# A vision-transformer block on one core: ScalarE issues three of the five tiles of x on its own queue, and the third tile goes ahead of the attention weights

## The chip, the core and the metric

The kernel runs on one core of one Trainium2 chip. The core has five engines that run side by side, each through its own instructions in order: TensorE (PE: matmuls, with its weight loads PEld), VectorE (DVE), ScalarE (ACT), GpSimd (POOL) and SyncE (SP). They meet through semaphores. Transfers between the chip's memory and the core's buffers are issued by an engine and carried by 16 DMA engines. The metric is the device time in microseconds, the median over runs.

## What is computed

```python
h = tok(x)                                  # 16 images, 36 patches + 1 class token each: 592 tokens of 192
h = h + attn(layernorm(h))                  # linear attention with random features, 12 heads, and its own layernorm
h = h + ffn(layernorm(h))                   # 8 experts (192 -> 768 -> 192), the best 2 per token

def tok(x):
    patches = x.reshape(b, c, hp, P, wp, P).transpose(0, 2, 4, 1, 3, 5).reshape(b, hp * wp, c * P * P)
    t = jnp.einsum('bnk,dk->bnd', patches, proj_w) + proj_b
    return jnp.concatenate([cls, t], axis=1) + pos_embedding
```

All is float32. The change touches only how the inputs of the first line, and the weights of the second, arrive.

## The kernel before

The 592 tokens are padded to 640 and cut into T = 5 tiles of 128. x comes as five blocks of 128 x 768, tile by tile, into `x_sb`; `embed_sb` holds the embedding's weights, `pos_sb` the position terms. The order of the work is written out by hand: each engine has one list, and `wait_ge` puts a semaphore's wait in front of the instruction that follows.

*SP* (L328 to L373) issues nearly all transfers, in this order: the two halves of `embed_sb` with the two halves of x's tile 0 behind each (L333, L335), `pos_sb` (L336), x's tile 1 (L337), `wr` (L338, the last 64 rows of the attention weights), `wa` (L339, the first 128 rows), `ident` (L340), x's tiles 2, 3 and 4 (L341 to L343), then the weights of the output projection, the tables for routing, and the first two of eight experts (L350, L351).

*TensorE* first turns over matmuls on zeros to keep busy (L648, `keep_clock(8)`). Then it embeds the tiles: six matmuls of x against `embed_sb` (L670; each shows as two rows) and one for the positions (L674), into one of the two halves of the PSUM buffer `tokP`. Tile t waits for its x (L663); from tile 2 on it also waits until the tile two before has been copied out (L665, `h_ready`). Behind tile t, from tile 2 on, comes the turn (transposition) of the normalised tile t - 2 (L655, L656).

*ScalarE* (L456 on) starts with two casts of `wr` (L461), behind a wait for it (L459). Then, per tile, it copies the embedded tile from PSUM to `h` (L473); after tile 0 it casts `wa` (L476); and it takes the high part of each turned tile (L467, L468).

*VectorE* computes the mean and variance of each `h` tile (L1024 to L1029), normalises it to `xn1` (L1033) when POOL has supplied the inverse root `rstd` (L390), and takes the low parts of weights and turned tiles (L1040, L1047, L1062).

After the embedding come queries, keys and values, the attention, the routing of tokens to experts, 17 blocks of 128 expert rows, and for each block a scatter with addition into `out` that POOL issues (L453), one at a time (L451).

Of the kernel before, what the change touches and what calls it, by code (L numbers as in the profile page):

```python
# [31 lines left out]
D = 192  # L32
DR = D - 128
KC = PATCH * PATCH * C // 128
# [54 lines left out]
def vit_tower(nc, xT, embed_w, pos_w, ident_w, att_a, att_b, att_r, route_w, prefix_w, expert_w, empty_w, slots, out):  # L89
    ctx = ExitStack()  # L90
    with ctx:
# [6 lines left out]
        def sem(name):  # L98
            return ctx.enter_context(nc.semaphore(name))
# [88 lines left out]
        with ExitStack() as embedding:  # L188
            x_sb = embedding.enter_context(nc.sbuf_tensor("x_sb", [128, T, KC * 128], F32))
# [33 lines left out]
        x_landed = [sem(f"x_landed{t}") for t in range(T)]  # L223
        embed_landed = [sem(f"embed_landed{n}") for n in range(2)]
        first_landed = [sem(f"first_landed{n}") for n in range(2)]
# [102 lines left out]
        @block.sync  # L328
        def _(sp):

            for half in range(2):
                c, w = KC * 128 // 2, KC * D // 2
                sp.dma_start(embed_sb[:].rearrange("p c d -> p (c d)")[:, w * half:w * (half + 1)],  # L333
                             embed_w[:, w * half:w * (half + 1)]).then_inc(embed_landed[half], 16)
                sp.dma_start(x_sb[:, 0, c * half:c * (half + 1)], xT[0][:, c * half:c * (half + 1)]).then_inc(first_landed[half], 16)  # L335
            sp.dma_start(pos_sb[:], pos_w).then_inc(pos_landed, 16)  # L336
            sp.dma_start(x_sb[:, 1, :], xT[1]).then_inc(x_landed[1], 16)  # L337
            sp.dma_start(wr[:], att_r).then_inc(wr_landed, 16)  # L338
            sp.dma_start(wa[:], att_a).then_inc(wa_landed, 16)  # L339
            sp.dma_start(ident[:], ident_w).then_inc(ident_landed, 16)  # L340
            sp.dma_start(x_sb[:, 2, :], xT[2]).then_inc(x_landed[2], 16)  # L341
            sp.dma_start(x_sb[:, 3, :], xT[3]).then_inc(x_landed[3], 16)
            sp.dma_start(x_sb[:, 4, :], xT[4]).then_inc(x_landed[4], 16)  # L343
            sp.dma_start(wb[:], att_b).then_inc(wb_landed, 16)
            sp.dma_start(prefix_raw[:], prefix_w).then_inc(prefix_landed, 16)
            sp.dma_start(rc[:], route_w).then_inc(rc_landed, 16)

            def load(e):

                sp.dma_start(w_raw[e][:, W_L:W_2], expert_w[e][:, 0:2 * F]).then_inc(w_landed[e], 16)  # L350
                sp.dma_start(w2_raw[e][:, :, 1, :],  # L351
                             expert_w[e][:, 2 * F:].rearrange("p (j d) -> p j d", d=D)).then_inc(w_landed[e], 16)

            load(0)
            load(1)
            sp.dma_start(slots[128 * FIRST:, :], empty_w).then_inc(slots_cleared, 16)

            sp.wait_ge(o_turned, 4)
            sp.wait_ge(y_done, T)
            for e in range(2, E):  # L360
                load(e)
            for t in range(T):
                n = 128 if t < T - 1 else LAST
                sp.wait_ge(ve_ready[2], t + 1)
                sp.dma_start(out[128 * t:128 * t + n, :], res[0:n, t, :]).then_inc(out_started, 16)

            sp.wait_ge(tags_done, NQ)
            sp.wait_ge(scattered, 16 * 2 * T)
            for b in range(FIRST, NB):
                if b - HELD >= FIRST:  # L370
                    sp.wait_ge(out_stored, 16 * (b - HELD + 1))
                sp.dma_start(held_rows[:, b % HELD, :], slots[128 * b:128 * (b + 1), :]).then_inc(row_landed[b % HELD], 16)
            sp.wait_ge(out_stored, 16 * NB)  # L373
# [81 lines left out]

        @block.scalar  # L456
        def _(act):

            act.wait_ge(wr_landed, 16)  # L459
            for at in (0, DR):  # L460
# [19 lines left out]
            for i in range(2 * NG):  # L480
# [3 lines left out]
                c = slice(HALF * n, HALF * (n + 1))  # L484
# [72 lines left out]
            for t in range(T + 1):  # L557
# [6 lines left out]
                if t >= 1:  # L564
                    act.wait_ge(turned, T + t)
                    c = slice(128 * (t - 1), 128 * t)
# [855 lines left out]
```

## Time and profile before

| | |
|---|---|
| median of 3 runs | 186.28 us (183.38 to 186.77) |
| the profiled execution | 185.53 us |
| its span, first to last instruction | 183.6 us |
| PE busy | 163.7 us, 89% of the span |
| PEld busy | 153.8 us, 84% |
| DVE busy | 116.9 us, 64% |
| ACT busy | 98.7 us, 54% |
| POOL busy | 63.6 us, 35% |
| moved by the transfers | 21.02 MB, 114 GB/s over the span |

Times inside the execution count from the first instruction. The span does not hold what lies around it, here 1.9 us. A busy share is an average over stages with quite different limits, so the stage that a change touches has to be looked at by itself: what each engine waited for, and which wait ended last.

### The profile page before, as it was taken

Reading aid. Unit: us, or ns where it says so; the run is one execution under the profiler, and the core shown is the slowest. Engines: PE = TensorE matmul, PEld = TensorE weight load, DVE = VectorE, ACT = ScalarE, POOL = GpSimd, SP = SyncE. Lnnn points to the kernel's source line nnn. Section 1 sums busy time; section 2 is a strip of 40 time slices with the busy share of each in tenths; the row PEclk is TensorE's granted clock in tenths of the full one; section 3 lists DMA queues with packets and bytes.
Section 4 is the critical chain, followed back from the end, with each engine's and each line's share of the span. In section 5 each row is a group of like instructions: output and inputs, shape, how many; then the busy total and the mean of one; then the engine's idle time right before and its main releaser. Section 6 shows DMA issues by size and latency. Waiting matters only on the chain.

```text
span 183.6 us, 3562 instructions
## 1 busy us (share of the span) xinstructions
PE 163.7 (89%) x1226; PEld 153.8 (84%) x1226; DVE 116.9 (64%) x318; ACT 98.7 (54%) x203; POOL 63.6 (35%) x71
## 2 busy tenths in 40 slices
PE   7799999999999998799859994998899999999740
PEld 7678787999999977799759994988799999999730
DVE  1046697875667995986158987889965555566410
ACT  2052288987711355913276879594555555555400
POOL 8013138800001452157761331133333333333333
PEclk9999999999999999579978699699999999999995
DMA  5999910000000099999710720220222432222221
GB/s 185 285 390 387 475 49 0 0 5 2 4 0 4 0 332 380 370 367 377 260 30 20 180 23 2 21 21 4 43 44 44 54 51 31 27 21 21 21 25 21
DMA packets 14931, 21.02 MB, mean 114 GB/s; under 512 B 1226, under 2 KB 12570, under 8 KB 14882
## 3 DMA queue, kind: packets, MB, share of 16 engines
q1 hardware_dynamic: 12018, 18.16, 28.9%
q0 software_dynamic: 2896, 2.62, 10.2%
q8 instruction: 11, 0.18, 0.4%
q14 instruction: 6, 0.05, 0.1%
HBM read 17.70 MB, written 4.42 MB: 120 GB/s over the span
## 4 chain that ended last, share of the span: by engine, by line
PE 32%; DMA 25%; DVE 23%; issue 9%; ACT 4%; SPq 2%; POOLq 1%; POOL 1%; DVEq 0%; ACTq 0%
DMA out<-y,held_rows 21%; PE turnP L735 4%; DMA x_sb<-xT 4%; PE featP L782 4%; PE featP L879 4%; PE tokP L670 3%; PE featP L841 3%; PE featP L761 3%; DVE hl L1310 3%; DVE ew L1106 2%; DVE ew L1109 2%; ACT ew L506 2%; DVE ew L1112 1%; PE tokP L981 1%; DVE y L1317 1%
## 5 line engine op out<-in xcount | busy, mean ns | idle before, releaser
L957 PE MATMUL featP<-ew,xs 128*128 (+1 forms) x170 | 35.7, 358 | 3.8 <-issue 2.4
L981 PE MATMUL tokP<-ew,hh 128*128 (+1 forms) x102 | 33.5, 387 | 3.8 <-DVE hl L1310 3.7
L957 PEld LDWEIGHTS featP<-ew,xs 128*128 128x128 f32 x170 | 30.2, 195 | 4.7 <-issue 4.5
L453 POOL DMA_INDIRECT out<-y,held_rows x13 | 20.2, 1554 | 38.1 <-DMA out<-y,held_rows 30.0
L983 PE MATMUL tokP<-ew,hl 128*128 (+1 forms) x102 | 26.9, 264 | 0.0
L981 PEld LDWEIGHTS tokP<-ew,hh 128*128 128x128 f32 x102 | 21.1, 207 | 5.5 <-issue 5.5
L390 POOL TENSOR_TENSOR rstd<-ve,mhalf 128x1 f32<-128x1 f32 x15 | 9.4, 624 | 43.4 <-DVE ve L1029 43.4
L589 ACT ACTIVATE act_full<-featP 128x768 f32<-128x768 f32 x17 | 13.8, 812 | 16.1 <-PE featP L957 16.1
L983 PEld LDWEIGHTS tokP<-ew,hl 128*128 128x128 f32 x102 | 21.3, 209 | 0.0
L1317 DVE SCALAR_TENSOR_TENSOR y<-tokP,slot_gate,y_low 128x192 f32<-128x192 f32 x17 | 7.1, 418 | 22.2 <-ACT y_low L603 20.4
L1310 DVE TENSOR_TENSOR hl<-turnP,hh 128x384 fp32r<-128x384 f32 x34 | 17.4, 552 | 5.5 <-issue 4.6
L597 ACT CAST hh<-turnP 128x384 fp32r<-128x384 f32 x34 | 14.7, 480 | 1.1 <-remote 0.9
L603 ACT ACTIVATE y_low<-tokP,slot_gate 128x192 f32<-128x192 f32 x17 | 7.1, 418 | 12.8 <-PE tokP L983 12.0
L967 PE MATMUL turnP<-ident,act_full 128*128 128x128 f32 x102 | 13.9, 273 | 0.0
L453 POOL DMA_INDIRECT out<-y,row x4 | 6.3, 1576 | 18.6 <-DVE y L1317 13.5
L648 PE MATMUL tokP<-spare 128*128 128x128 f32 x66 | 11.7, 339 | 1.1 <-DVE spare L1036 1.1
L670 PE MATMUL tokP<-embed_sb,x_sb 128*128 128x192 f32 x60 | 11.2, 335 | 1.5 <-DMA x_sb<-xT 1.5
L670 PEld LDWEIGHTS tokP<-embed_sb,x_sb 128*128 128x128 f32 x60 | 9.9, 196 | 2.3 <-DMA x_sb<-xT 1.9
L648 PEld LDWEIGHTS tokP<-spare 128*128 128x128 f32 x66 | 10.5, 244 | 1.1 <-DVE spare L1036 1.1
L967 PEld LDWEIGHTS turnP<-ident,act_full 128*128 128x128 f32 x102 | 11.3, 140 | 0.0
L1112 DVE TENSOR_TENSOR ew<-w_raw,ew 128x1152 fp32r<-128x1152 f32 x8 | 10.7, 1343 | 0.0
L506 ACT CAST ew<-w_raw 128x1152 fp32r<-128x1152 f32 x8 | 9.2, 1152 | 0.0
(202 smaller groups left out, 347.5 us busy)
## 6 DMA issues: line engine op xcount, KB each, us to landing
w_raw<-expert_w SPq DMA_DIRECT2D x8, 768.0 KB, 8.3
w_raw<-expert_w SPq DMA_DIRECT2D x8, 576.0 KB, 9.5
x_sb<-xT SPq DMA_DIRECT2D x4, 384.0 KB, 7.0
slots<-empty_w SPq DMA_DIRECT2D x1, 1306.5 KB, 13.7
held_rows<-slots SPq DMA_DIRECT2D x13, 100.5 KB, 2.3
embed_sb<-embed_w SPq DMA_DIRECT2D x2, 288.0 KB, 3.2
wa<-att_a SPq DMA_DIRECT2D x1, 418.0 KB, 6.7
x_sb<-xT SPq DMA_DIRECT2D x2, 192.0 KB, 3.4
```

What stands on the lines that cost most here:

```text
L453: nc.gpsimd.indirect_dma_start(out=out[:, :], out_offset=bass.IndirectOffsetOnAxis(ap=where, axis=0), in_=y[:, b % 4, :], in_offset=None, ...
L506: nc.scalar.copy(ew2[:, e, :, 0, :], w2_raw[e][:, :, 1, :]).then_inc(w_high, 1)
L589: nc.scalar.activation(act_full[:].rearrange("p (n f) -> p n f", n=2), featP[:, 1, :, 0:F // 2], ACT.Gelu_apprx_tanh).then_inc(gelu_done, 1)
L597: nc.scalar.copy(hh[:, c], turnP[:, half, 0:F // 2]).then_inc(hid_high, 1)
L648: pe.matmul(tokP[:, bank, 256:384], spare[:], spare[:], start=True, stop=True)
L670: pe.matmul(tokP[:, t % 2, 0:D], x_sb[:, t, 128 * c:128 * (c + 1)], embed_sb[:, c, :], start=(c == 0), stop=False)
L957: mm = pe.matmul(featP[:, 1, half, 0:F // 2], xs[:, q % 2, g, c], up_cols(b, part + F // 2 * half), start=(k == 0), stop=(k == len(terms) ...
L967: mm = pe.transpose(turnP[:, j // 3, 128 * (j % 3):128 * (j % 3 + 1)], act_full[:, 128 * j:128 * (j + 1)], ident[:])
L981: pe.matmul(tokP[:, b % 2, 0:2 * D], hh[:, c], down_cols(b, j, 2), start=(j == 0), stop=(j == FC - 1), skip_group_check=True)
L983: mm = pe.matmul(tokP[:, b % 2, 0:D], hl[:, c], down_cols(b, j, 1), start=False, stop=(j == FC - 1), skip_group_check=True)
L1112: nc.vector.tensor_tensor(ew2[:, e, :, 1, :], w2_raw[e][:, :, 1, :], ew2[:, e, :, 0, :].bitcast(F32), ALU.subtract).then_inc(w_split, 1)
L1310: nc.vector.tensor_tensor(hl[:, c], turnP[:, half, 0:F // 2], hh[:, c].bitcast(F32), ALU.subtract).then_inc(hid_low, 1)
```

## The change

ScalarE gets four issues at the head of its list, ahead of its wait for `wr`: the two halves of x's tile 0, tile 1 and tile 3. SP keeps the others. Tile 2 of x moves up SP's list, to directly behind `pos_sb` and ahead of `wr`, `wa` and `ident`; tile 4 stays behind them. Semaphores, sizes and destinations are the same.

```diff
             for half in range(2):
-                c, w = KC * 128 // 2, KC * D // 2
+                w = KC * D // 2
                 sp.dma_start(embed_sb[:].rearrange("p c d -> p (c d)")[:, w * half:w * (half + 1)],
                              embed_w[:, w * half:w * (half + 1)]).then_inc(embed_landed[half], 16)
-                sp.dma_start(x_sb[:, 0, c * half:c * (half + 1)], xT[0][:, c * half:c * (half + 1)]).then_inc(first_landed[half], 16)
             sp.dma_start(pos_sb[:], pos_w).then_inc(pos_landed, 16)
-            sp.dma_start(x_sb[:, 1, :], xT[1]).then_inc(x_landed[1], 16)
+            sp.dma_start(x_sb[:, 2, :], xT[2]).then_inc(x_landed[2], 16)
             sp.dma_start(wr[:], att_r).then_inc(wr_landed, 16)
             sp.dma_start(wa[:], att_a).then_inc(wa_landed, 16)
             sp.dma_start(ident[:], ident_w).then_inc(ident_landed, 16)
-            sp.dma_start(x_sb[:, 2, :], xT[2]).then_inc(x_landed[2], 16)
-            sp.dma_start(x_sb[:, 3, :], xT[3]).then_inc(x_landed[3], 16)
             sp.dma_start(x_sb[:, 4, :], xT[4]).then_inc(x_landed[4], 16)
...
         @block.scalar
         def _(act):
+
+            for half in range(2):
+                c = KC * 128 // 2
+                act.dma_start(x_sb[:, 0, c * half:c * (half + 1)], xT[0][:, c * half:c * (half + 1)]).then_inc(first_landed[half], 16)
+            act.dma_start(x_sb[:, 1, :], xT[1]).then_inc(x_landed[1], 16)
+            act.dma_start(x_sb[:, 3, :], xT[3]).then_inc(x_landed[3], 16)

             act.wait_ge(wr_landed, 16)
```

## Rows read from the trace of the kernel before

**Rows 1.** The page, part 2: 40 equal slices of the span, in tenths.
```profile
PEclk9999999999999999579978699699999999999995
DMA  5999910000000099999710720220222432222221
```

**Rows 2.** Waits, 0 to 30 us: who waited for whom, total, times, longest.
```profile
ACT w_in_h L461 <- DMA wr<-att_r: 7.7, 1, 7.7
...
PE tokP L670 <- DMA x_sb<-xT: 1.5, 3, 0.8
```

**Rows 3.** Timeline, 0 to 20 us: start, duration, what, idle time before and its releaser.
```profile
0.74 1.28 ACT L461 ACT_TABLE_LOAD   x1 [0.74 <-PEq L1410]
...
1.18 0.42 SPq L335 DMA_DIRECT2D x_sb<-xT  x1
...
6.17 1.21 PE L670 MATMUL tokP<-embed_sb,x_sb 128*128 128x192 f32 x6 [0.20 <-DMA x_sb<-xT]
...
8.75 2.22 PE L670 MATMUL tokP<-embed_sb,x_sb 128*128 128x192 f32 x12 [0.84 <-DMA x_sb<-xT]
...
9.68 1.37 ACT L461 CAST w_in_h<-wr 64x576 fp32r<-64x576 f32 x2 [7.66 <-DMA wr<-att_r]
...
11.07 0.32 ACT L473 COPY h<-tokP 128x192 f32<-128x192 f32 x1
...
11.90 2.22 PE L670 MATMUL tokP<-embed_sb,x_sb 128*128 128x192 f32 x12 [0.42 <-DMA x_sb<-xT]
...
12.95 0.38 DVE L1033 TENSOR_SCALAR xn<-h,mv,rstd 128x192 f32<-128x192 f32 x1 [0.76 <-POOL rstd L390]
...
14.57 0.33 PE L655 MATMUL turnP<-ident,xn 128*128 128x128 f32 x1
...
18.34 0.29 DVE L1047 TENSOR_TENSOR xl<-turnP,xh 128x128 fp32r<-128x128 f32 x1 [0.23 <-ACT xh L468]
```

**Rows 4.** Windows: length, busy times by engine, then granted clock, DMA share, GB/s.
```profile
0.00:6.10 6.10, 4.92 (x22) 4.62 (x22) 0.60 (x2) 1.28 (x1) 4.40 (x10) 1.00 0.69 216
0.00:8.70 8.70, 6.65 (x30) 5.87 (x30) 0.60 (x2) 1.28 (x1) 4.40 (x10) 1.00 0.79 236
0.00:9.66 9.66, 7.56 (x35) 6.78 (x36) 0.60 (x2) 1.28 (x1) 4.40 (x10) 1.00 0.81 240
...
0.00:11.00 11.00, 8.90 (x43) 7.89 (x43) 1.22 (x3) 2.58 (x3) 4.40 (x10) 1.00 0.83 259
...
0.00:11.86 11.86, 9.38 (x44) 8.08 (x44) 1.75 (x5) 3.42 (x5) 4.40 (x10) 1.00 0.85 269
2.00:9.00 7.00, 5.96 (x29) 5.17 (x28) 0.00 (x0) 0.02 (x1) 2.93 (x5) 1.00 0.97 296
9.00:14.00 5.00, 4.58 (x26) 3.88 (x25) 2.43 (x9) 2.66 (x5) 0.57 (x1) 1.00 1.04 388
```

**Rows 5.** Transfers by line: times issued, KB each, median us to landing.
```profile
x_sb<-xT SPq DMA_DIRECT2D x4, 384.0 KB, 7.0
...
embed_sb<-embed_w SPq DMA_DIRECT2D x2, 288.0 KB, 3.2
...
x_sb<-xT SPq DMA_DIRECT2D x2, 192.0 KB, 3.4
...
wr<-att_r SPq DMA_DIRECT2D x1, 195.0 KB
...
pos_sb<-pos_w SPq DMA_DIRECT2D x1, 126.8 KB
```

**Rows 6.** Timeline of POOL: two of the last scatters into out.
```profile
131.73 1.55 POOL L453 DMA_INDIRECT out<-y,held_rows  x1 [4.03 <-DVE y L1317]
135.97 1.56 POOL L453 DMA_INDIRECT out<-y,held_rows  x1 [2.69 <-DMA out<-y,held_rows]
```

**Rows 7.** Windows around one fall of TensorE's clock, columns as in rows 4.
```profile
110.00:113.00 3.00, 0.67 (x7) 0.43 (x4) 1.81 (x5) 2.95 (x7) 0.00 (x0) 1.00 0.09 11
114.00:118.00 4.00, 4.00 (x18) 4.00 (x17) 3.91 (x10) 1.64 (x3) 1.54 (x1) 0.57 0.23 25
```

## The prediction

> **What bounds the kernel now.** I read the page first: the DMA engines are full over the first five slices, up to about 23 us, and TensorE's granted clock is full there [rows 1]. A change to early transfers can act only in that stretch, so the rest of the reading stays inside it, apart from one look at whether a shift of the start reaches the end. The waits of the first 30 us come next [rows 2]: the embedding's matmuls (L670) stood 1.5 us in three waits for tiles of x. That is all that x's transfers cost TensorE. Beside it stands a longer wait, 7.7 us of ScalarE for wr. It looks harmless, since ScalarE has nothing else to do, but the timeline shows what is queued behind it [rows 3]: ScalarE runs in order, so its casts of wr (L461, 9.68) come before its copy of the first embedded tile out of PSUM (L473, 11.07 to 11.39). Tile 2's matmuls need both x's tile 2 and that copy, because tokP has two banks and tile 2 reuses tile 0's (L664, L665). They began at 11.90, after a wait of 0.42 put down to x. The copy had ended only 0.51 before. So the start of tile 2 has two releasers nearly tied, x's third tile and wr, and the change moves them in opposite directions.
>
> From 11.90 on TensorE goes through tiles 2, 3 and 4 with turns between them, and the later stages hang on it. The last part of the kernel is a row of scatters on POOL: the one at 131.73 still waited 4.03 us for y; of the 11 that follow it, the first, at 135.97, comes 4.24 us later and waits for the one ahead of it, as do the rest [rows 6]. So a shift of the embedding runs through to y and from there to the end, one for one.
>
> **The change part by part.** *Issues.* SP loses five issues of some 0.4 us (0.42 in [rows 3]) and gets one of them (tile 2) back earlier; ScalarE gains four of the same kind. No ScalarE issue is in the trace; its nearest row is SP's 0.42, so I take 4 x 0.42 = 1.7 us. ScalarE does nothing until wr lands, so these cost nothing; without that cover they would delay L461 by 1.7 us. The table load (0.74, 1.28 us) is the one thing that can stand ahead of them: bounds 0 and 1.28 us for the first issue. I take 0, since the load belongs to L461 and the issues now stand ahead of that line; the other end is a rival below.
>
> *Order of bytes.* This is the term that decides. Sizes are from [rows 5], 1 KB being 1,024 bytes. Before, one queue carries, up to and with wr: 2 x 288 + 2 x 192 + 126.8 + 384 + 195 = 1,666 KB = 1.71 MB. wr landed at 9.66, when 240 GB/s x 9.66 us = 2.32 MB had moved in all [rows 4]; the 0.61 MB above its own sum are transfers behind it that were already under way. The same lead for x's tile 2 (2.59 MB of its own, 269 x 11.86 = 3.19 moved) is 0.60, for tile 1 (1.51 of its own, 236 x 8.7 = 2.05) 0.55, and for tile 0's second half 216 x 6.1 - 0.98 = 0.34 MB. (The times of landing are the ends of the waits at 6.17, 8.75, 9.68 and 11.90 [rows 3], less the few hundredths from a landing to the start it releases.)
>
> After it, SP's queue up to wr holds 2 x 288 + 126.8 + 384 + 195 = 1,282 KB = 1.31 MB, and ScalarE's 3 x 384 = 1,152 KB = 1.18 MB. No row shows how two such queues share the engines. Bounds: if SP's goes first, wr lands when 1.31 + 0.61 = 1.92 MB have moved, about 8.1 us (236 GB/s), and tile 0 of x comes late instead; if they take equal turns, when 2.49 + 0.61 = 3.10 MB have moved. I take equal turns, as nothing in the change gives either a priority. On before's curve 3.10 MB lie between 259 x 11.0 = 2.85 and 3.19 at 11.86: at 11.63 us. The second queue lets the first bytes start a little earlier, at most one issue of 0.42 us; I take half, so wr lands at 11.45, 1.8 us later than before.
>
> The engines' share was 0.97 over 2 to 9 us with one queue [rows 4], so a second one finds them occupied. The Trainium skill, page "DMA: Bandwidth & Descriptors", section "Issuing engines are not separate DMA queues", says that transfers issued from several engines run on the same 16 DMA engines and interleave, and that only issue time is saved. By that rule the curve stays and the sum is the +1.5 us below; if each queue brought its own rate it would be the -0.5 us of the second rival.
>
> *x.* Tile 1 is there when ScalarE's queue has moved 0.79 MB and SP's as much: 1.57 + 0.55 = 2.12 MB, at about 8.9 us less the same 0.2: 8.7, as before. Tile 0's second half now shares with the second half of embed_sb (0.59 MB on SP's): 1.18 + 0.34 = 1.52 MB, at about 6.8 us less 0.2: 6.6 instead of 6.1. Tile 0 then ends near 8.4 instead of 7.9 (8.75 less the wait of 0.84), still ahead of tile 1. Tile 2 of x: 2 x 1.11 + 0.60 = 2.83 MB, 10.9 less 0.2: 10.7, some 1.1 us earlier. That is the gain that the change can have, and at most 0.42 us of it was ever on TensorE's path.
>
> *The copy.* wr at 11.45, then 1.39 us of casts (9.68 to 11.07), then the copy of 0.32: done at 13.2. Tile 1 ends at 11.48 (11.90 less 0.42) as before, so tile 2 starts at 13.2 instead of 11.90: +1.3 us. wa, next on SP's queue, is moved likewise but is wanted only after the copy, so it adds nothing. VectorE's chain starts from the copy, 1.8 us later, while TensorE's is 1.3 us later. xn of tile 0 (12.95 to 13.33) would end at 15.1, ahead of its turn (14.57 + 1.3 = 15.9), but VectorE works the tiles in one row with a wait for rstd in each (0.76 at 12.95), so it carries the other 0.5 us on, less slack such as the 0.23 us at 18.34 [rows 3]. Bounds for this 0 and 0.5; I take 0.2.
>
> Sum: 1.3 + 0.2 = +1.5 us. The profiled execution took 185.53 us (a span of 183.6 and 1.9 around it), so it becomes 187.0 us. It lies 0.75 us under the median of the three runs shown (186.28); I keep its own sum, as the runs spread over 3.4 us.
>
> **The rivals.** *wr takes the place of x* (the forecast): 187.0, with bounds 186.3 (equal turns, but ScalarE's queue often short of work) and 188.0 (VectorE's 0.5 in full and no earlier start). For it: the tie at 11.39 and 11.90.
>
> *The two queues move more together.* The rate was 296 GB/s over 2 to 9 us and 388 over 9 to 14, at nearly the same share [rows 4]. Were 388 reached from 2 us on, 3.10 MB would be moved at 10.0 us; with a smaller lead too, wr lands at 9.6 as before, tile 1 starts as tile 0 ends, and tile 2 starts right after the copy, 0.5 us earlier: 185.0. Even then wr limits what is won. Against it: the share of 0.97.
>
> *The clock falls.* TensorE now idles from 11.48 to 13.2. In the trace it idled 2.4 us within 110 to 113, and the clock over 114 to 118 was 0.57 of full, that is mostly at 1.2 GHz [rows 7]; the waits of 0.84 and 0.42 us in the embedding cost no clock. The point is between: if wr lands past 12.2 the new wait reaches 2.4 us. A fall like that one costs 4 us x 0.43 = 1.7 us more: 188.7, and with two such stretches 190.5. This is the way to clearly slower.
>
> *ScalarE issues late.* If the table load stays ahead, SP's queue runs 1.28 us (0.4 MB) alone: tile 1 of x lands at about 1.57 + 0.39 + 0.55 = 2.51 MB, 10.1 us, and ends at 12.8; wr at 2.49 - 0.39 + 0.61 = 2.71, 10.6 us, copy done at 12.3. Tile 2 starts at 12.8: +0.9, 186.4. x then sets the end instead of wr.
>
> **How the numbers follow.** Chances: wr 0.50, more rate 0.26, clock 0.13, late issue 0.11. The time is that of the first, 187.0. The range takes in the second and third and the bounds of the others: 184.3 to 189.5. About 2% (3.7 us) is what a measurement of this kernel can tell from no change, and the spread of the runs shown is nearly that. The first, second and fourth cases lie inside it; of the clock's 0.13 I put 0.08 past it, 0.01 more for a wr later than worked out, and 0.03 on faster, for early transfers better than any bound here: faster 0.03, same 0.88, slower 0.09.
>
> **What would show it.** Right: ScalarE's wait for wr ends near 11.4; tile 2's first matmul waits for ScalarE's copy of h, not for x, and starts near 13.2; ScalarE's issues begin near 0.74; the rate over 2 to 9 us stays near 300 GB/s; all later stages keep their lengths. Wrong: wr lands at 10 or earlier, a rate near 390 in the first 9 us, the table load ahead of the issues, or a clock under full within 9 to 20 us.

## The result, and the profile after

The changed kernel took 186.77 us (median of 42 runs), the kernel before 186.03 (42 runs beside them); the ratio is 1.0084, with an interval of 1.0052 to 1.0117. That is 1.6 us more (0.0084 x 186.03; 1.0 to 2.2 by the interval): slower, by less than 2%. Single runs of one and the same kernel spread over several us, the slowest at the lowest mean granted clock of TensorE (for the changed kernel 0.989 in the run of 183.98 us, 0.913 in that of 192.68), so the ratio compares the means of those runs that lie within 1.5% of the fastest of their kernel, while the medians of all runs are only 0.74 us apart. Below, the stages are compared within the profiles, up to the point where the clock first differs.

The profiled execution of the changed kernel took 184.53 us, its span 182.7, less than before's 183.6: in it the clock fell nowhere ahead of the very end, while in before's it fell several times from the seventeenth slice on. From the page, part 2 (40 slices, as in [rows 1]) and the line of part 3 for the new queue (packets, MB, share):

```profile
PEclk9999999999999999999999999999999999999995
DMA  6999920000000069999921720221133332221212
...
q10 hardware_dynamic: 576, 1.18, 2.1%
```

ScalarE's queue is q10 and moved the 1.18 MB of the working. Now the waits of the first 30 us, answering to [rows 2]:

```profile
ACT w_in_h L464 <- DMA wr<-att_r: 7.5, 1, 7.5
...
PE tokP L673 <- ACT h L476: 1.6, 1, 1.6
...
PE tokP L673 <- DMA x_sb<-xT: 1.2, 3, 0.5
```

The waits for x went from 1.5 to 1.2 us, and there is a new one, 1.6 us for ScalarE's copy. (Lines have moved by 3: L461, L473, L670 and L723 are now L464, L476, L673 and L726.) The timeline shows where, beside [rows 3]:

```profile
0.74 0.89 ACTq L458 DMA_DIRECT2D x_sb<-xT  x2
...
2.64 1.28 ACT L464 ACT_TABLE_LOAD   x1 [2.64 <-issue]
...
6.72 1.21 PE L673 MATMUL tokP<-embed_sb,x_sb 128*128 128x192 f32 x6 [0.40 <-DMA x_sb<-xT]
...
8.93 2.22 PE L673 MATMUL tokP<-embed_sb,x_sb 128*128 128x192 f32 x12 [0.47 <-DMA x_sb<-xT]
...
11.38 1.37 ACT L464 CAST w_in_h<-wr 64x576 fp32r<-64x576 f32 x2 [7.46 <-DMA wr<-att_r]
...
12.78 0.32 ACT L476 COPY h<-tokP 128x192 f32<-128x192 f32 x1
...
13.24 2.19 PE L673 MATMUL tokP<-embed_sb,x_sb 128*128 128x192 f32 x12 [1.57 <-ACT h L476]
...
14.65 0.38 DVE L1036 TENSOR_SCALAR xn<-h,mv,rstd 128x192 f32<-128x192 f32 x1 [0.76 <-POOL rstd L387]
...
23.14 0.40 PE L726 MATMUL featP<-xh,w_in_h 128*128 128x296 f32 x1
```

wr came 1.7 us later (11.38 against 9.68), the copy therefore 1.71, and tile 2's matmuls 1.34 (13.24 against 11.90). x's tile 2 had landed at 9.9 (issued by SP at 2.13, 7.8 us to landing) and lay there for more than three microseconds. The shift then stays: the first matmul of the query projection, the last row above, was at 21.84 before, 1.30 earlier; SP's first load of expert 2 was at 63.38 and is at 64.67, 1.29 later. Behind 73 us the clocks of the two profiles part (over 73 to 80 us it was 0.52 in before's and 1.00 in the changed kernel's). Windows, beside [rows 4]:

```profile
0.00:11.00 11.00, 8.75 (x42) 7.60 (x42) 0.60 (x2) 1.28 (x1) 4.41 (x10) 1.00 0.86 259
0.00:11.86 11.86, 9.41 (x44) 7.89 (x44) 0.60 (x2) 1.76 (x2) 4.41 (x10) 1.00 0.87 267
...
2.00:9.00 7.00, 5.81 (x29) 4.81 (x27) 0.00 (x0) 1.28 (x1) 2.93 (x5) 1.00 1.00 324
9.00:14.00 5.00, 3.42 (x19) 2.93 (x20) 1.45 (x4) 2.57 (x5) 0.00 (x0) 1.00 1.05 341
```

When wr landed, 3.0 MB had moved (between 259 x 11.0 = 2.85 and 267 x 11.86 = 3.17), against 2.3 before. And POOL's scatters keep their step, as in [rows 6]: 4.27 us from one to the next, the first of the two still waiting for y.

```profile
130.81 1.55 POOL L450 DMA_INDIRECT out<-y,held_rows  x1 [4.03 <-DVE y L1320]
135.08 1.56 POOL L450 DMA_INDIRECT out<-y,held_rows  x1 [2.73 <-DMA out<-y,held_rows]
```

### The profile page after: what moved, and what is told of

It reads as the page before. It is cut to its first block, busy times and chain, and to the rows that moved or that the text cites. A ratio compares the mean times of both kernels' runs of the same rounds, so it can differ in the third digit from the quotient of the medians.

```text
span 182.7 us, 3562 instructions
## 1 busy us (share of the span) xinstructions
PE 157.2 (86%) x1226; PEld 146.3 (80%) x1226; DVE 116.2 (64%) x318; ACT 98.6 (54%) x203; POOL 64.9 (36%) x71
## 3 DMA queue, kind: packets, MB, share of 16 engines
q10 hardware_dynamic: 576, 1.18, 2.1%
## 4 chain that ended last, share of the span: by engine, by line
PE 48%; DVE 23%; DMA 10%; ACT 7%; issue 7%; POOLq 1%; SPq 1%; POOL 1%; DVEq 0%; ACTq 0%
PE featP L960 10%; PE tokP L984 7%; DMA out<-y,held_rows 6%; DMA wr<-att_r 5%; PE turnP L738 4%; PE featP L785 4%; PE tokP L673 3%; PE featP L844 3%; PE featP L764 3%; PE tokP L986 3%; PE turnP L970 3%; DVE hl L1313 2%; DVE ew L1112 2%; DVE ew L1109 2%; ACT ew L509 2%
## 5 line engine op out<-in xcount | busy, mean ns | idle before, releaser
L960 PE MATMUL featP<-ew,xs 128*128 (+1 forms) x170 | 34.1, 346 | 4.2 <-issue 2.4
L984 PE MATMUL tokP<-ew,hh 128*128 (+1 forms) x102 | 30.6, 362 | 5.9 <-DVE hl L1313 3.6
L960 PEld LDWEIGHTS featP<-ew,xs 128*128 128x128 f32 x170 | 29.0, 188 | 5.3 <-issue 5.3
L984 PEld LDWEIGHTS tokP<-ew,hh 128*128 128x128 f32 x102 | 19.1, 188 | 8.1 <-issue 8.1
L986 PE MATMUL tokP<-ew,hl 128*128 (+1 forms) x102 | 25.6, 251 | 0.0
L986 PEld LDWEIGHTS tokP<-ew,hl 128*128 128x128 f32 x102 | 19.5, 191 | 0.0
L970 PE MATMUL turnP<-ident,act_full 128*128 128x128 f32 x102 | 13.9, 273 | 0.0
L606 ACT ACTIVATE y_low<-tokP,slot_gate 128x192 f32<-128x192 f32 x17 | 7.1, 419 | 12.4 <-PE tokP L986 12.0
L673 PE MATMUL tokP<-embed_sb,x_sb 128*128 128x192 f32 x60 | 11.1, 332 | 2.8 <-ACT h L476 1.6
L673 PEld LDWEIGHTS tokP<-embed_sb,x_sb 128*128 128x128 f32 x60 | 9.6, 190 | 3.8 <-issue 1.8
L651 PE MATMUL tokP<-spare 128*128 128x128 f32 x66 | 10.6, 317 | 1.1 <-DVE spare L1039 1.1
L1115 DVE TENSOR_TENSOR ew<-w_raw,ew 128x1152 fp32r<-128x1152 f32 x8 | 10.7, 1343 | 0.0
L651 PEld LDWEIGHTS tokP<-spare 128*128 128x128 f32 x66 | 9.6, 226 | 1.1 <-DVE spare L1039 1.1
## 6 DMA issues: line engine op xcount, KB each, us to landing
w_raw<-expert_w SPq DMA_DIRECT2D x8, 768.0 KB, 10.7
```

Source lines behind the costliest of these rows:

```text
L651: pe.matmul(tokP[:, bank, 256:384], spare[:], spare[:], start=True, stop=True)
L673: pe.matmul(tokP[:, t % 2, 0:D], x_sb[:, t, 128 * c:128 * (c + 1)], embed_sb[:, c, :], start=(c == 0), stop=False)
L960: mm = pe.matmul(featP[:, 1, half, 0:F // 2], xs[:, q % 2, g, c], up_cols(b, part + F // 2 * half), start=(k == 0), stop=(k == len(terms) ...
L970: mm = pe.transpose(turnP[:, j // 3, 128 * (j % 3):128 * (j % 3 + 1)], act_full[:, 128 * j:128 * (j + 1)], ident[:])
L984: pe.matmul(tokP[:, b % 2, 0:2 * D], hh[:, c], down_cols(b, j, 2), start=(j == 0), stop=(j == FC - 1), skip_group_check=True)
L986: mm = pe.matmul(tokP[:, b % 2, 0:D], hl[:, c], down_cols(b, j, 1), start=False, stop=(j == FC - 1), skip_group_check=True)
```

## Experiments

Theory W is the prediction's: wr lands later, its casts hold ScalarE, ScalarE holds the copy of tile 0, the copy holds tile 2. Rival I: the issues on ScalarE, or a second queue as such, cost the time. Rival X: tile 2 of x itself is late; the landing at 9.9 has answered it for the changed kernel. Theory V came up while the two traces were compared: VectorE's list is held by wr too, as its subtraction for wr stands ahead of tile 0's statistics. All runs are in one table, each by one profiled execution, with starts in us: ScalarE's first cast of wr, the first embedding matmul of tiles 1 and 2 and what released the latter, the first matmul of the query projection, SP's first load of expert 2. The cast starts within hundredths of wr's landing, except in 3, 8, 10 and 11, where it stands behind tile 1's copy. In all of them the clock was full until tile 2 began. 8 and 10, the same kernel, differ by 0.02 us at most.

| kernel | cast of wr | tile 1 | tile 2 | held by | query projection | load of expert 2 |
|---|---|---|---|---|---|---|
| before | 9.68 | 8.75 | 11.90 | x | 21.84 | 63.38 |
| changed | 11.38 | 8.93 | 13.24 | copy | 23.14 | 64.67 |
| 1: wr ahead of x's tile 2 | 9.50 | 9.73 | 12.39 | tile 1 | 22.33 | 63.86 |
| 2: copy ahead of the casts | 11.41 | 8.89 | 11.56 | tile 1 | 22.63 | 63.94 |
| 3: tiles ahead of weights | 12.16 | 9.18 | 11.84 | tile 1 | 22.42 | 63.73 |
| 4: the queues only | 9.66 | 9.61 | 12.65 | x | 22.59 | 64.13 |
| 5: the order only | 11.25 | 8.46 | 13.11 | copy | 23.01 | 64.54 |
| 6: wr behind wa | 12.13 | 8.80 | 13.98 | copy | 25.52 | 67.08 |
| 7: other bytes ahead | 11.48 | 8.08 | 13.33 | copy | 26.50 | 68.06 |
| 8: weights in the gap | 11.91 | 8.92 | 11.59 | tile 1 | 21.52 | 63.07 |
| 9: wr in 64 rows | 10.16 | 9.83 | 12.50 | tile 1 | 22.43 | 63.99 |
| 10: as 8, again | 11.90 | 8.91 | 11.58 | tile 1 | 21.52 | 63.05 |
| 11: as 8, one queue | 11.75 | 8.76 | 11.70 | x | 21.64 | 63.19 |

**1. wr ahead of x's tile 2.**

```diff
-            sp.dma_start(x_sb[:, 2, :], xT[2]).then_inc(x_landed[2], 16)
             sp.dma_start(wr[:], att_r).then_inc(wr_landed, 16)
+            sp.dma_start(x_sb[:, 2, :], xT[2]).then_inc(x_landed[2], 16)
```

> The changed kernel with one swap on SP's queue: wr ahead of x's tile 2. Theory W (wr's landing holds ScalarE, which holds the copy of tile 0, which holds tile 2): wr has 0.92 MB of SP's queue and as much of ScalarE's ahead of it, 1.84 MB and a lead of 0.5, so it lands near 9.5 instead of 11.36; the copy ends near 11.2, and tile 2 starts when tile 1 is done or its x is there, 11.5 to 11.9 instead of 13.24, and the first matmul of the query projection (23.14 in the changed kernel, 21.84 before) at 21.4 to 22.0. Rival I (the four issues on ScalarE, or the second queue as such, are what costs): tile 2 still starts near 13.2. Rival X (tile 2 of x is late): it starts later than 13.2 or waits for x.

wr landed 1.9 us earlier and the wait for the copy was gone (timeline):

```profile
9.50 1.37 ACT L464 CAST w_in_h<-wr 64x576 fp32r<-64x576 f32 x2 [5.58 <-DMA wr<-att_r]
9.73 2.22 PE L673 MATMUL tokP<-embed_sb,x_sb 128*128 128x192 f32 x12 [0.89 <-DMA x_sb<-xT]
...
12.39 2.22 PE L673 MATMUL tokP<-embed_sb,x_sb 128*128 128x192 f32 x12
```

The four issues on ScalarE and the second queue are all still there, so they are not what held tile 2 until 13.24. (The fourth experiment shows what the second queue costs by itself.) Tile 2 starts without a wait for the copy, but 0.5 us later than expected, and the query projection at 22.33 instead of 21.4 to 22.0, because tile 1 was late (9.73 instead of 8.93). This belongs to the last section.

**2. ScalarE's copy of tile 0 ahead of its casts of wr.** The two casts go from the head of the list to behind `if t == 0:`, after the copy.

```diff
-            act.wait_ge(wr_landed, 16)
-            for at in (0, DR):
-                nc.scalar.copy(w_in_h[at:at + DR, 1, 0:QKV], wr[0:DR, R_QK:R_QK + QKV]).then_inc(win_high, 1)
...
                 if t == 0:
+                    act.wait_ge(wr_landed, 16)
+                    for at in (0, DR):
+                        nc.scalar.copy(w_in_h[at:at + DR, 1, 0:QKV], wr[0:DR, R_QK:R_QK + QKV]).then_inc(win_high, 1)
```

> The changed kernel with ScalarE's copy of tile 0 moved ahead of its two casts of wr; transfers as they were. Theory W: wr still lands near 11.4, but tile 2 no longer waits for it and starts at 11.5 to 11.9, behind tile 1. Theory V (VectorE's list is held by wr as well, as its subtraction for wr stands ahead of tile 0's statistics): the normalised tile 0 still comes near 14.6, its row of tiles ends as in the changed kernel, and the first matmul of the query projection stays near 23.0; without V it comes at 21.6 to 21.9. Rival I: tile 2 near 13.2.

wr as late as in the changed kernel, and tile 2 at 11.56: the order on ScalarE is what makes wr matter to TensorE, which is W's middle step by itself. But of the 1.68 us won at tile 2, only 0.51 were left at the query projection (timeline):

```profile
11.56 2.22 PE L672 MATMUL tokP<-embed_sb,x_sb 128*128 128x192 f32 x12
...
14.30 0.38 DVE L1035 TENSOR_SCALAR xn<-h,mv,rstd 128x192 f32<-128x192 f32 x1 [0.76 <-POOL rstd L387]
...
21.88 0.33 PE L657 MATMUL turnP<-ident,xn 128*128 128x128 f32 x1 [0.97 <-DVE xn L1035]
```

VectorE normalised tile 0 only 0.35 us earlier, and at the end of the row TensorE waited 0.97 for it. The 22.63 lies between what was expected with V (23.0) and without it (21.6 to 21.9). So V holds for most of what was left: two lists wait for wr, and freeing one hands the wait to the other. The third and the eighth experiment free both.

**3. Weights behind the tiles in both lists.** ScalarE casts wr and wa behind tile 1's copy, VectorE subtracts both behind tile 2's statistics.

```diff
-                if t == 0:
+                if t == 1:
+                    act.wait_ge(wr_landed, 16)
...
-                if t == 1:
+                if t == 2:
                     dve.wait_ge(win_high, 3)
+                    nc.vector.tensor_tensor(w_in_l[0:DR, 1, 0:QKV], wr[0:DR, R_QK:R_QK + QKV], w_in_h[0:DR, 1, 0:QKV].bitcast(F32),
+                                            ALU.subtract).then_inc(win_split, 1)
```

> The changed kernel with the work on wr and wa moved back in both lists: ScalarE casts them after the copy of tile 1, VectorE subtracts them after tile 2's statistics. Transfers as they were. Theories W and V together: tile 2 starts at 11.5 to 11.9 and nothing holds the tiles behind it, so the first query matmul comes at 21.4 to 21.9, 1.3 to 1.7 us ahead of the changed kernel and level with before or up to 0.4 ahead; time some 0.1% to 0.2% under before, which the spread of runs may hide. If only W holds, 23.0; rival I: 23.1 and a ratio near 1.008.

Ratio 0.9986 (0.9944 to 1.0027). Tile 2 came at 11.84 as expected; the query projection at 22.42, not 21.9. VectorE's timeline shows the two subtractions between the statistics of tile 2 and its normalising, where nothing hides them:

```profile
15.44 0.29 DVE L1046 TENSOR_TENSOR xl<-turnP,xh 128x128 fp32r<-128x128 f32 x1 [1.32 <-ACT xh L467]
...
16.76 0.74 DVE L1061 TENSOR_TENSOR w_in_l<-wr,w_in_h 64x576 fp32r<-64x576 f32 x1
17.42 1.01 DVE L1063 TENSOR_TENSOR w_in_l<-wa,w_in_h 128x832 fp32r<-128x832 f32 x1
18.88 0.38 DVE L1035 TENSOR_SCALAR xn<-h,mv,rstd 128x192 f32<-128x192 f32 x1 [0.45 <-POOL rstd L387]
```

A place badly chosen: 1.32 us of idle time lay just ahead (first row). The eighth experiment uses it.

**4 and 5. Each half of the change alone.** Four keeps the queues and puts x's tile 2 back; five is the kernel before with tile 2 ahead of wr.

```diff
-            sp.dma_start(x_sb[:, 2, :], xT[2]).then_inc(x_landed[2], 16)
             sp.dma_start(wr[:], att_r).then_inc(wr_landed, 16)
             sp.dma_start(wa[:], att_a).then_inc(wa_landed, 16)
             sp.dma_start(ident[:], ident_w).then_inc(ident_landed, 16)
+            sp.dma_start(x_sb[:, 2, :], xT[2]).then_inc(x_landed[2], 16)
```

> The changed kernel with tile 2 of x back behind ident: only the second queue is left of the change. Theory W: wr lands near 9.5, the copy ends near 11.2; but x's tile 2 now has 1.81 MB of SP's queue and 1.18 of ScalarE's ahead of it, with a lead of 0.5 it lands at 12.4 to 12.9, so tile 2 starts there, waiting for x and not for the copy; the query projection starts 0.4 to 1.1 later than before (21.84), at 22.2 to 22.9. Rival I: 13.2 and a wait for the copy. If the second queue raised the rate, both would land by 11 and tile 2 would start by 11.7.

```diff
             sp.dma_start(x_sb[:, 1, :], xT[1]).then_inc(x_landed[1], 16)
+            sp.dma_start(x_sb[:, 2, :], xT[2]).then_inc(x_landed[2], 16)
             sp.dma_start(wr[:], att_r).then_inc(wr_landed, 16)
             sp.dma_start(wa[:], att_a).then_inc(wa_landed, 16)
             sp.dma_start(ident[:], ident_w).then_inc(ident_landed, 16)
-            sp.dma_start(x_sb[:, 2, :], xT[2]).then_inc(x_landed[2], 16)
```

> The kernel before with one swap: x's tile 2 ahead of wr, all on SP's one queue. Theory W: wr has 1.71 + 0.39 = 2.10 MB and the lead of 0.61 ahead of it, so it lands at 10.6 instead of 9.66, the copy ends at 12.4, tile 2 starts there instead of 11.90, waiting for the copy; query projection at 22.2 to 22.4 (21.84 before). Rival I (the second queue or ScalarE's issues are the cost): nothing of the change's loss appears and tile 2 starts at 11.5 to 11.9, as its x comes earlier.

Timeline of the fourth, then of the fifth:

```profile
12.65 2.22 PE L673 MATMUL tokP<-embed_sb,x_sb 128*128 128x192 f32 x12 [0.31 <-DMA x_sb<-xT]
```

```profile
11.25 1.36 ACT L461 CAST w_in_h<-wr 64x576 fp32r<-64x576 f32 x2 [9.24 <-DMA wr<-att_r]
...
13.11 2.19 PE L670 MATMUL tokP<-embed_sb,x_sb 128*128 128x192 f32 x12 [1.91 <-ACT h L473]
```

The queues alone cost 0.75 us at the query projection, since x's tiles 1 and 2 both come later; there wr was no later than before. The order alone cost 1.17, on one queue and with nothing on ScalarE: wr at 11.25, later than the 10.6 worked out, and tile 2 at 13.11 instead of 12.4. So W needs no second queue, and of the two halves the order is the one that makes wr late. The two halves do not add (0.75 + 1.17 against 1.30): tile 2 waited for x in the fourth and for the copy in the fifth, so they press on different releasers of the same matmul.

**6. More bytes ahead of wr.** wr and wa change places in the changed kernel.

```diff
-            sp.dma_start(wr[:], att_r).then_inc(wr_landed, 16)
             sp.dma_start(wa[:], att_a).then_inc(wa_landed, 16)
+            sp.dma_start(wr[:], att_r).then_inc(wr_landed, 16)
```

> The changed kernel with wr and wa swapped on SP's queue, so 0.43 MB more ahead of wr. Theory W: wr lands 1.1 to 1.5 us later, near 12.5 to 12.9, and tile 2 starts at 14.3 to 14.7 instead of 13.24, still waiting for the copy; the query projection moves by as much, to 24.2 to 24.6. Rival I: 13.2 and 23.1. TensorE's wait then reaches 2.6 us or more, so the clock may fall behind it.

Tile 2 moved by 0.74 with wr's 0.75, less than the 1.1 expected but one for one. Then the clock fell (timeline, then windows as in [rows 4]):

```profile
13.98 3.66 PE L673 MATMUL tokP<-embed_sb,x_sb 128*128 128x192 f32 x12 [2.44 <-ACT h L476]
```

```profile
9.00:13.90 4.90, 2.54 (x14) 2.02 (x13) 0.78 (x2) 1.72 (x4) 0.00 (x0) 1.00 1.05 347
...
15.00:18.00 3.00, 3.00 (x10) 2.56 (x9) 2.09 (x6) 0.00 (x0) 1.62 (x2) 0.51 1.08 372
18.00:20.00 2.00, 2.00 (x14) 1.77 (x14) 0.96 (x4) 0.64 (x3) 0.00 (x0) 1.00 0.97 368
```

**7. Other bytes in wr's place.** ident and prefix_raw, 192 KB, ahead of x's tile 2, wr behind it.

```diff
+            sp.dma_start(ident[:], ident_w).then_inc(ident_landed, 16)
+            sp.dma_start(prefix_raw[:], prefix_w).then_inc(prefix_landed, 16)
             sp.dma_start(x_sb[:, 2, :], xT[2]).then_inc(x_landed[2], 16)
```

> The changed kernel with ident and prefix_raw (192 KB in 128 rows each) ahead of x's tile 2, in the place where the first and fourth experiments had wr (195 KB in 65 rows), wr behind tile 2. In those two, tile 1's matmuls began at 9.6 to 9.7 against 8.9 where x's tile 2 came next, with 0.29 against 0.32 MB per us over 2 to 9 us. If wr's shape slows the queues, tile 1 starts at 8.8 to 9.1 here; if any smaller transfer in that place does, or the difference comes from run to run, 9.5 to 9.8. Theory W: wr has 0.2 MB more ahead of it than in the changed kernel, tile 2 starts at 13.6 to 13.9.

Tile 1 came at 8.08, earlier than in any other kernel, so not every small transfer there delays it; and wr, with 0.2 MB more ahead, landed only 0.1 us later than in the changed kernel, as more had moved by then (274 GB/s x 11.46 us = 3.14 MB against 2.99). Tile 2 started at 13.33, ahead of the 13.6 to 13.9 expected, after a wait of 2.52 us, and the clock fell here too, for longer:

```profile
13.33 3.18 PE L673 MATMUL tokP<-embed_sb,x_sb 128*128 128x192 f32 x12 [2.52 <-ACT h L476]
```

```profile
14.50:21.00 6.50, 6.50 (x21) 5.59 (x20) 3.94 (x12) 0.64 (x3) 2.02 (x3) 0.50 1.06 376
```

The granted clock of 0.50 is the lower level, 1.2 GHz. With tile 2 1.43 us later than before, the query projection was 4.66 later: the difference, 3.2 us, is the clock's. In the sixth it was 3.68 - 2.08 = 1.6 us.

**8, 10 and 11. The order of the lists mended.** The third experiment with VectorE's subtractions in its gap, in front of `x_low`; run twice; and once with the transfers of before.

```diff
                     normalise(0, t - 1, h, xn1)
+                if t == 2:
+                    dve.wait_ge(win_high, 3)
...
                 if t >= 2:
                     x_low(t - 2)
```

> The third experiment with VectorE's two subtractions for wr and wa moved ahead of its first turned tile, where it sat idle 1.32 us, instead of behind the statistics of tile 2. Theory V (what is left of the loss is these 1.75 us in VectorE's row of tiles): the normalised tile 3 comes near 20.7 instead of 21.6 and the first query matmul at 21.6 to 21.8 instead of 22.42, level with before (21.84) and 1.3 to 1.5 ahead of the changed kernel. If VectorE's row is not what binds, it stays at 22.4. Time: 0.0 to 0.3% under before, not to be told from it.

> The eighth experiment once more (weights cast behind tile 1's copy, subtracted in VectorE's gap, the changed transfers), since its first timing, 1.0114, went against its stages, which were 0.3 us ahead of before at the first load of expert 2. If that timing was the clock's, which fell for 10 us in the experts' stage there, the first query matmul again comes at 21.4 to 21.8 and the ratio is within 0.995 to 1.008; if something behind the embedding is slower in this order, the ratio is again above 1.008 and a stage after 63 us shows it.

> The transfers of before, all on SP in their old order, with the two lists of the eighth experiment. Theory W: before had only 0.5 us between the copy and x's tile 2, so with the copy out of the way tile 2 still waits for x and starts at 11.8 to 12.0; the query projection at 21.6 to 21.9 and the ratio within 0.5% of 1. If the changed transfers were worth something by themselves, the eighth experiment's tile 2 (11.59) and query projection (21.52) are ahead of this one's by 0.2 to 0.4 us.

The tenth's timeline, then the eleventh's:

```profile
11.58 2.22 PE L672 MATMUL tokP<-embed_sb,x_sb 128*128 128x192 f32 x12
...
14.21 0.75 DVE L1056 TENSOR_TENSOR w_in_l<-wr,w_in_h 64x576 fp32r<-64x576 f32 x1 [0.36 <-ACT w_in_h L478]
...
14.88 1.01 DVE L1058 TENSOR_TENSOR w_in_l<-wa,w_in_h 128x832 fp32r<-128x832 f32 x1
```

```profile
11.70 2.22 PE L669 MATMUL tokP<-embed_sb,x_sb 128*128 128x192 f32 x12 [0.21 <-DMA x_sb<-xT]
```

With the changed transfers the query projection came at 21.52 in both runs: 1.62 us ahead of the changed kernel and 0.32 ahead of before. With the old ones it came at 21.64. So what the change sought is there, 0.12 us of it by the transfers (0.2 to 0.4 were expected), once nothing on wr stands in front of the tiles. The whole time does not resolve it. The ratios to before were 1.0114 (1.0044 to 1.0184) and, for the same kernel again, 0.9965 (0.9888 to 1.0041); the eleventh had 0.9975 (0.9868 to 1.0081). Two timings of one kernel lie 1.5% apart, which is more than all that is at stake, so I claim the stages and no total.

**9. wr in 64 rows.** The first experiment with wr's 65th row sent later by itself.

```diff
-            sp.dma_start(wr[:], att_r).then_inc(wr_landed, 16)
+            sp.dma_start(wr[0:DR], att_r[0:DR]).then_inc(wr_landed, 16)
             sp.dma_start(x_sb[:, 2, :], xT[2]).then_inc(x_landed[2], 16)
...
             sp.dma_start(prefix_raw[:], prefix_w).then_inc(prefix_landed, 16)
+            sp.dma_start(wr[DR:DR + 1], att_r[DR:DR + 1]).then_inc(wr1_landed, 16)
```

> The first experiment (wr ahead of x's tile 2) with wr's 65th row, which only the output projection reads, sent later by itself, so that wr is 64 rows. There tile 1 began at 9.73, against 8.8 to 9.2 where x's tile 2 came next. If the odd count of rows is what slows the queues, tile 1 begins at 8.8 to 9.2 and tile 2 right behind it, at 11.5 to 11.9; if the count has nothing to do with it, tile 1 at 9.6 to 9.8 and tile 2 at 12.3 to 12.5 as there. Theory W either way: wr at 9.3 to 9.7 and no wait of tile 2 for the copy.

Tile 1 began at 9.83, so the odd count of rows is not the reason; wr itself landed at 10.14, behind the 9.3 to 9.7 expected:

```profile
9.83 2.22 PE L675 MATMUL tokP<-embed_sb,x_sb 128*128 128x192 f32 x12 [1.06 <-DMA x_sb<-xT]
10.16 1.37 ACT L466 CAST w_in_h<-wr 64x576 fp32r<-64x576 f32 x2 [6.24 <-DMA wr<-att_r]
```

## Why the prediction held, and where it did not

*The mechanism and its size.* wr was put at 11.45 and ended its wait at 11.38; the copy's end at 13.2, it was 13.1; tile 2 at 13.2, it was 13.24, waiting for the copy. The first, second and fifth experiments show the steps one by one: wr earlier, no wait; the copy ahead of wr, no wait; the order alone, the wait again. The issues began at 0.74 with the table load behind them at 2.64, as taken, so the rival of the late issue fell.

*The landing of wr was right by two errors that cancel.* By 11.36 us, when it landed, 263 GB/s x 11.36 us = 2.99 MB had moved in the changed kernel, and as much in before's by that time. So the curve was the old one there, although its parts were not (324 GB/s over 2 to 9 us instead of 296, 341 over 9 to 14 instead of 388), and the 0.2 us for an earlier start was not won. The lead was 2.99 - 2.49 = 0.50 MB instead of 0.61, which made wr some 0.3 us earlier than taken. Equal turns fit this run and the others: bytes ahead of wr, plus a lead of 0.43, 0.42, 0.61, 0.47, 0.45 and 0.53 MB, had moved when it landed in experiments 1, 4, 5, 6, 7 and 9. What put the sums of the fifth to seventh and the ninth off by 0.3 to 0.6 us was mostly the curve, which does not stay the same when wr's place changes (last section).

*The second rival*, more rate from two queues, was worth 28 GB/s early and was lost again after 9 us. Over 2 to 9 us the sixth came to 339, the fourth to 284, and on one queue the fifth to 307. So the kernel with two queues is not as such the one with more rate. The sentence of the Trainium skill ("DMA: Bandwidth & Descriptors", "Issuing engines are not separate DMA queues") that transfers from several engines interleave on the same DMA engines, and only issue time is saved, agrees with the rows: 267 GB/s over the first 11.86 us with two queues, 269 with one.

*Steps that missed.* VectorE's share, +0.2 us with bounds 0 and 0.5, was nothing: the shift was 1.34 us at tile 2 and 1.30 at the query projection, so the sum's step of 1.5 was 1.3 in the profile. VectorE normalised tile 2 1.70 us later than before (19.43 against 17.73) and tile 3 only 1.38 (21.78 against 20.40): its idle time took up the lag. That VectorE's list hangs on wr in its own right (V) was not in the prediction at all, though the waits of before pointed there:

```profile
DVE w_in_l L1040 <- ACT w_in_h L461: 8.9, 1, 8.9
```

It does not change this sum, but it is what made the second experiment give only 0.5 us. Tile 1 of x was put at 8.7 and its matmuls began at 8.93; tile 2 of x at 10.7 and came at 9.9; neither set the end.

*The time.* 187.0 against 186.77, and a ratio whose 1.6 us has the 1.3 of the stages inside its interval. The sum stood on one execution in which the clock had fallen several times; the changed kernel's profile, where it did not, took 184.53. So the agreement of the two totals to 0.2 us is partly luck; the shift of the stages is the part that was forecast, and also the part that is shown. The ratio is weaker than its interval: the eighth and tenth experiments, one kernel timed twice (6 and 12 runs), had intervals that do not even overlap.

*The clock.* It was given 0.13, with the fall put between waits of 0.84 and 2.4 us. The profile of the changed kernel shows a wait of 1.57 and no fall, the fifth experiment one of 1.91 and none; the sixth and seventh reached 2.44 and 2.52 and it fell in both, at a price of 1.6 and 3.2 us where 1.7 for each stretch had been worked out. Six of the 42 runs of the changed kernel took over 190 us and none of the 42 of before beside them; but two of 24 later runs of before did too (190.32 and 190.42). Whether the six are this fall was not seen in a trace and stays open.

## What to carry to other kernels

When a transfer is moved ahead, ask what is moved back, and read from the in-order list of each engine what stands behind its wait: here 195 KB that TensorE never read in this stage held its third tile by way of ScalarE. Where two releasers of one instruction lie within half a microsecond, as the copy and x did, pulling at one gains at most that half, and pushing the other costs all that goes beyond it: here the copy came 1.71 us later and the matmul 1.34. Take weights that are wanted later out of the way of the tiles in every list that touches them, because freeing one list alone hands the wait to the next.

## What the runs showed of the hardware that was not expected

With wr on SP's queue ahead of x's tile 2, tile 1's matmuls began at 9.73, 9.61 and 9.83, waiting for x on ScalarE's queue (experiments 1, 4 and 9), and the rate over 2 to 9 us was 294, 284 and 279 GB/s. With x's tile 2 next they began at 8.80 to 9.18 in the changed kernel and experiments 2, 3, 6, 8 and 10, with 318 to 339 GB/s. The same bytes were ahead of tile 1 in both. It is not the count of rows (experiment 9), nor any 0.2 MB in that place (experiment 7: 8.08 and 333 GB/s, with rows of 512 and 1,024 bytes instead of 3,072).

The low rate goes with wr's own transfer. In each kernel where wr's landing can be read, the two microseconds before it are slow and the two behind it fast, with the DMA share at 1.00 to 1.08 in all of them (windows; then before and the changed kernel by the microsecond, last column):

| kernel | wr landed, us | GB/s in the 2 us before | GB/s in the 2 us behind |
|---|---|---|---|
| before | 9.66 | 280 | 394 |
| changed | 11.36 | 284 | 386 |
| 1 | 9.48 | 304 | 392 |
| 2 | 11.39 | 267 | 391 |
| 4 | 9.64 | 309 | 390 |
| 5 | 11.23 | 245 | 395 |
| 6 | 12.11 | 276 | 404 |
| 7 | 11.46 | 301 | 402 |
| 9 | 10.14 | 303 | 390 |

```profile
8.00:9.00 1.00, 0.25 (x1) 0.26 (x2) 0.00 (x0) 0.00 (x0) 0.00 (x0) 1.00 1.03 270
10.00:11.00 1.00, 1.00 (x7) 0.78 (x6) 0.62 (x1) 0.97 (x2) 0.00 (x0) 1.00 1.04 399
```

```profile
8.00:9.00 1.00, 0.53 (x3) 0.23 (x3) 0.00 (x0) 0.00 (x0) 0.00 (x0) 1.00 1.06 398
10.00:11.00 1.00, 1.00 (x8) 0.85 (x6) 0.00 (x0) 0.00 (x0) 0.00 (x0) 1.00 0.95 268
```

So the slow stretch moves with wr. With wr early it lies ahead of tile 1's landing, which fits the late tile 1; with wr late it lies behind it, which fits the fifth experiment's wr at 11.25. The changed kernel is slow over 5 to 7 us as well (306 and 274 GB/s), so wr's may not be the only such transfer. These are readings of nine traces, not a test of a cause: why the rate is low while wr is on its way stays open.
